# Attention inside a fused block: the high part of k on VectorE, and one maximum for two heads

## What was changed

The rounded copy of k, `kTh`, goes from ScalarE (`k_copy`) to VectorE (`k_high`). On VectorE it stands between the two `inverse_sums`, and `k_low` and `q_low` change places: `q_low` now comes last, behind the odd probT eviction and `k_low`. The two banks of a unit become one tensor of 1,024 columns, and one reduction takes the four maxima of both heads (two heads, two blocks of rows) in place of two of 512 columns. The exps of both heads wait for it.

```diff
-        SC = [[ctx.enter_context(nc.psum_tensor(f"SC{i}{h}", [P, 512], F32)) for h in range(2)] for i in range(2)]
+        SCORES = [ctx.enter_context(nc.psum_tensor(f"SC{i}", [P, 1024], F32)) for i in range(2)]
+        SC = [[t[:, h * 512:(h + 1) * 512] for h in range(2)] for t in SCORES]
...
-            def k_copy(b, s):
-                k = step_of(b, s)
-                act.wait_ge(k_ps, k + 1)
-                if not is_step0(b, s):
-                    act.wait_ge(scores_ps, 4 * k)
-                nc.scalar.activation(kTh[:], k_bank(b, s)[:], ACT.Copy).then_inc(k_hi, 1)
-
             def exps(b, u, h):
                 g = at(b, u)
-                act.wait_ge(bias_ready, 2 * g + h + 1)
+                act.wait_ge(bias_ready, g + 1)
...
                     if valid(nb) and not is_step0(b, s):
                         q_copy(nb, ns)
-                        k_copy(nb, ns)
...
+            def k_high(b, s):
+                k = step_of(b, s)
+                dve.wait_ge(k_ps, k + 1)
+                if not is_step0(b, s):
+                    dve.wait_ge(scores_ps, 4 * k)
+                nc.vector.tensor_copy(kTh[:], k_bank(b, s)[:]).then_inc(k_hi, 1)
+
...
             def maxima(b, u):
-                for h in range(2):
-                    dve.wait_ge(scores_ps, 2 * at(b, u) + h + 1)
-                    nc.vector.tensor_reduce(
-                        nbias[u % 4][:, 2 * h:2 * h + 2], SC[u % 2][h][:].rearrange("p (c k) -> p c k", c=2),
-                        AX.X, ALU.max, negate=True).then_inc(bias_ready, 1)
+                dve.wait_ge(scores_ps, 2 * at(b, u) + 2)
+                nc.vector.tensor_reduce(nbias[u % 4][:], SCORES[u % 2][:].rearrange("p (r k) -> p r k", r=4),
+                                        AX.X, ALU.max, negate=True).then_inc(bias_ready, 1)
...
                     if valid(b):
                         inverse_sums(b, 2 * s)
+                    if valid(nb):
+                        k_high(nb, ns)
                     if is_step0(b, s):
+                        k_low(0, 1)
                         q_low(0, 1)
-                        k_low(0, 1)
                     if valid(b):
                         inverse_sums(b, 2 * s + 1)
-                    if valid(nb) and not is_step0(b, s):
-                        q_low(nb, ns)
                     if valid(tb):
                         probT_odd(tb, 2 * ts)
                     if valid(nb) and not is_step0(b, s):
                         k_low(nb, ns)
+                        q_low(nb, ns)
...
+            k_high(0, 0)
+            k_low(0, 0)
             q_low(0, 0)
-            k_low(0, 0)
```

More of the change, by code:

```diff
@@ L836, in batch @@
                                 q_copy(0, 1)
-                                k_copy(0, 1)
                     if valid(nb) and not is_step0(b, s):
                         q_copy(nb, ns)
-                        k_copy(nb, ns)
                     if valid(tb):
@@ L892, in _ @@
             q_copy(0, 0)
-            k_copy(0, 0)
             v_copy(0, 0)
```

## The computation

```python
def _L0_attn_ref(x, w_q, w_k, w_v, w_o):          # 16 heads of 64
    scale = 1.0 / jnp.sqrt(64.0)
    q = jnp.einsum('bsd,hdk->bhsk', x, w_q)
    k = jnp.einsum('bsd,hdk->bhsk', x, w_k)
    v = jnp.einsum('bsd,hdk->bhsk', x, w_v)
    scores = jnp.einsum('bhqk,bhmk->bhqm', q, k) * scale
    weights = jax.nn.softmax(scores, axis=-1)
    z = jnp.einsum('bhqm,bhmk->bhqk', weights, v)
    z = jnp.transpose(z, (0, 2, 1, 3)).reshape(b, s, h * dk)
    return x + jnp.einsum('bse,ed->bsd', z, w_o)

x = x + 0.5 * _L0_ffn_ref(_layernorm(x), ...)
x = x + _L0_attn_ref(_layernorm(x), ...)
x = x + 0.5 * _L0_ffn_ref(_layernorm(x), ...)
```

## Where the time went without the edit

| | |
|---|---|
| median of 3 runs | 738.69 us (737.77 to 740.9) |
| profiled execution, its time / its span | 737.66 us / 735.9 us |
| busy share of the span | TensorE 93%, VectorE 71%, ScalarE 72%, GpSimd 51% |
| granted TensorE clock, mean; in the steps from 391 to 467 us | 0.95; 1.00 |
| mean of nine windows of 8.4 us from 391.4 us on | TensorE busy 8.38 us, VectorE 6.74, ScalarE 7.20, GpSimd 4.26 |
| one maximum over 512 columns (L997), mean | 684 ns, 256 of them |
| kTh copy on ScalarE (L780), mean from 190 to 650 us | 639 ns |
| qTl, kTl, zl (L987, L992, L1019), odd probT (L1013), mean | 692, 681, 681, 683 ns |

### Profiler output for the unedited kernel

The page is one execution under the profiler, slowest core; times in us unless marked ns, Lnnn a source line. Parts: engine busy times, 40 slices in busy tenths (PEclk is TensorE's granted clock), DMA queues, the critical chain, the costliest instruction groups (busy, mean ns, idle before and its releaser), DMA issues.

```text
span 735.9 us, 16019 instructions
## 1 busy us (share of the span) xinstructions
PE 685.0 (93%) x5506; PEld 539.7 (73%) x5506; DVE 523.4 (71%) x1394; ACT 526.2 (72%) x1601; POOL 372.3 (51%) x254
## 2 busy tenths in 40 slices
PE   5881998999999999999999999999999999999893
PEld 3840976777777777777777777777777777786493
DVE  6870535867888788778878787888778777875351
ACT  2660325798888888887888888888888888884131
POOL 4676352445444474646446654644474546444243
PEclk9565899899999999999999999999999999999897
DMA  9972250000000000010001000100000000000230
GB/s 257 322 245 65 69 175 16 16 15 2 1 1 1 28 33 2 1 31 31 1 1 48 6 1 2 38 2 1 17 10 1 2 16 7 1 2 19 75 87 26
DMA packets 37519, 30.78 MB, mean 42 GB/s; under 512 B 3994, under 2 KB 34413, under 8 KB 37440
## 3 DMA queue, kind: packets, MB, share of 16 engines
q1 hardware_dynamic: 32192, 23.14, 10.9%
q0 software_dynamic: 4096, 5.94, 2.4%
q10 hardware_dynamic: 1152, 0.69, 0.3%
HBM read 15.40 MB, written 18.97 MB: 47 GB/s over the span
## 4 chain that ended last, share of the span: by engine, by line
PE 79%; POOL 5%; DVE 5%; issue 4%; DMA 4%; ACT 2%; POOLq 0%; DVEq 0%; SPq 0%; ACTq 0%
PE Z L1295 15%; PE PT L1267 15%; PE SC L1252 13%; PE SC L1235 6%; PE SC L1236 4%; PE SC L1237 4%; POOL disp L364 4%; PE PJ L1309 2%; PE PJ L1313 2%; PE PJ L1310 2%; PE SC L1275 2%; PE SC L1277 2%; PE SC L1276 2%; PE PJ L425 2%; ACT shared L790 2%
## 5 line engine op out<-in xcount | busy, mean ns | idle before, releaser
L665 POOL TENSOR_TENSOR shared<-shared,rsum 128x1024 f32<-128x1024 f32 x128 | 239.9, 1894 | 211.6 <-DVE rsum L1006 211.6
L790 ACT ACTIVATE shared<-SC,nbias 128x256 f32<-128x256 f32 x512 | 234.7, 481 | 67.1 <-DVE nbias L997 67.1
L997 DVE TENSOR_REDUCE nbias<-SC 128x2 f32<-128x512 f32 x256 | 160.3, 684 | 9.6 <-PE SC L1252 8.7
L1267 PEld LDWEIGHTS PT<-ident,shared 128*128 128x128 f32 x1008 | 117.4, 141 | 20.3 <-issue 5.0
L1267 PE MATMUL PT<-ident,shared 128*128 128x128 f32 x1008 | 131.5, 274 | 0.0
L790 ACT ACTIVATION_READ_ACCUMULATOR shared<-SC,nbias 128x1 f32 x512 | 109.2, 213 | 0.0
L1013 DVE COPY X<-PT 128x512 f32<-128x512 f32 x125 | 85.4, 683 | 5.1 <-PE PT L1267 5.0
L800 ACT ACTIVATE X<-PT 128x512 f32<-128x512 f32 x125 | 80.0, 640 | 11.6 <-PE PT L1267 11.6
L1252 PE MATMUL SC<-kTh,qTh 64*128 64x256 f32 x512 | 79.5, 306 | 0.4 <-DVE yTl L979 0.2
L1006 DVE RECIPROCAL rsum<-sums 128x4 f32<-128x4 f32 x128 | 22.7, 177 | 73.4 <-ACT shared L790 73.4
L1252 PE MATMUL SC<-kTh,qTl 64*128 64x256 f32 x512 | 72.8, 280 | 0.0
(11 more groups left out here) (230 smaller groups left out, 1443.6 us busy)
## 6 DMA issues: line engine op xcount, KB each, us to landing
disp<-empty SPq DMA_DIRECT2D x8, 516.0 KB, 6.6
wqk<-disp SPq DMA_DIRECT2D x12, 258.0 KB, 2.8
X<-in_x_dram SPq DMA_DIRECT2D x4, 512.0 KB, 7.7
ewo<-in_wo_dram SPq DMA_DIRECT2D x8, 256.0 KB, 7.7
x_dram<-shared SPq DMA_DIRECT2D x4, 512.0 KB
X<-in_wi_dram SPq DMA_DIRECT2D x8, 256.0 KB, 6.5
shared<-x_dram SPq DMA_DIRECT2D x8, 256.0 KB, 3.1
out_dram<-r_row SPq DMA_DIRECT2D x7, 256.0 KB, 2.5
```

The source lines that it names most:

```text
L665: nc.gpsimd.tensor_tensor(v, v, bc(rsum[q][:], SEQ), ALU.mult).then_inc(prob_ready, 1)
L790: ins = nc.scalar.activation(prob[u % 4][:, h, c, :], SC[u % 2][h][:, c * SEQ:(c + 1) * SEQ], ACT.Exp, bias=nbias[u % 4][:, k:k + 1], accu ...
L997: nc.vector.tensor_reduce(nbias[u % 4][:, 2 * h:2 * h + 2], SC[u % 2][h][:].rearrange("p (c k) -> p c k", c=2), AX.X, ALU.max, negate=True ...
L1267: ins = nc.tensor.transpose(banks[h][:, j * SEQ + c * P:j * SEQ + (c + 1) * P], prob[u % 4][:, h, c, j * P:(j + 1) * P], ident[:])
```

## Expected

The prediction took TensorE alone to bound the attention steps, with room on VectorE. Gain at the transposes, loss at k and loss in first and last steps summed to -2 + 4 + 1 = +3 us: 741.0 us, range 736.5 to 746.0.

## Measured

Slower: a run takes 0.65% more time than it did.

| | before | after |
|---|---|---|
| median | 738.69 us (5 runs, 737.32 to 740.9) | 743.25 us (5 runs, 741.98 to 744.21) |
| ratio, 95% interval | | 1.0065 (1.0050 to 1.0079) |
| profiled execution / span | 737.66 / 735.9 us | 741.98 / 740.2 us |
| TensorE, VectorE, ScalarE busy | 93%, 71%, 72% | 93%, 75%, 67% |
| granted TensorE clock, 112 to 151 us; 151 to 650 us | 0.91; 1.00 | 1.00; 1.00 |

The kernel became slower by 4.6 us, and the interval of the ratio leaves out 1. All times are medians of runs that agree within some 0.6%; one run of 1332.9 us, of the kernel with a whole output matmul between q and k, stands apart for a reason not known, and its median leaves it out.

What follows compares the result with a forecast made beforehand.

Steps and rivals of the forecast that it cites:

- within half a per cent: Whole kernel: time stays within half a per cent of the kernel before; chance 0.52.
- the second likeliest case: Whole kernel: slower, outside the case of within half a per cent; chance 0.38.
- one term, the gain: Second transposes of the attention steps: their wait for the evictions goes, about 2 us gained in all.
- TensorE bounds the steps, VectorE has room: 64 attention steps of about 8.4 us: waits run through TensorE alone; VectorE is busy 6.7 us of a step.
- The long maximum makes about 1.22 us and sends the exps back by 0.53 us: VectorE's maxima: 1,024 columns take about 1.22 us against 0.684 us for 512; exps move back 0.53 us.
- The load of k is late by 0.17 us and its matmul loses 0.05 to 0.1 us, that of q escapes: Projections on TensorE: k's load starts at 404.00, not 403.83; 3 to 6 us lost over 60 steps; q just escapes.
- The second transposes (those of the step's second sequence, unit 1) no longer wait, 2 us gained: Attention steps: the transposes' wait for evictions, in 12 of 47 steps, costs 0.12 us of chain; about 2 us gained.
- end later by about what k_copy took: ScalarE: later exps are made up for by the k copy that left, so qTh and next scores keep their time.
- First and last steps lose about 1 us: First and last attention steps, which run on chains of exps: about 1 us lost.
- -2 + 4 + 1 = +3: Whole kernel: transposes gain 2 us, k matmul loses 4, first and last steps lose 1; slightly slower.

## Review

### Why the prediction was right in its direction and short in its size

The forecast was 741.0 us (736.5 to 746.0), a little slower, with "within half a per cent" as the likeliest case. Measured were 743.25 us against 738.69, 0.65% slower, so the second likeliest case came. The direction and the mechanism of the loss held; the size was short, since one term, the gain, was not there. The total stayed inside a range that is wide enough for that.

The main cause: one maximum over both heads holds back the first exp by 0.56 us, TensorE's list reaches the k projection before the exps have freed its bank, and the first matmul of k loses 0.08 us in every step. With the two maxima put back and only the copy of k and the order around it changed the kernel took 734.7 us, 8.5 us less than with both parts (ratio to before 0.9942, 0.9923 to 0.9961). In the two profiled executions 5.5 us of that lie in 58 steps of attention. The rest isn't located: of the runs of each kernel the profiled one was the slowest there (737.09 us) and the fastest with the change (741.98 us).

Point by point:

- **TensorE bounds the steps, VectorE has room.** Right. VectorE took over a copy of 0.69 us a step and was busy 75% of the span in place of 71%; with that part alone the 58 steps became shorter by 1.9 us.
- **The long maximum makes about 1.22 us and sends the exps back by 0.53 us.** Right: 1.221 us on average, and the first exp starts 2.30 us after the first load of the scores in place of 1.74. 512 columns more cost 1.221 - 0.684 = 0.54 us, 1.05 ns a column. The Trainium skill ("Vector Engine (DVE) Microarchitecture Reference", Measured stream behaviour on trn2) has 1.04 ns for a column and about 75 ns for each instruction in a row of them, measured on streams of integers. The trace agrees: by these figures an estimate for 512 columns is 0.61 us, and the second of a pair of 512 columns came 0.60 us behind the first. Joining two such instructions saved little of VectorE, which had time to spare: all the maxima kept it busy for 160.3 us before and 152.1 after, 0.06 us a unit. It lets one reader wait for the other's half.
- **The load of k is late by 0.17 us and its matmul loses 0.05 to 0.1 us, that of q escapes.** Right, with a load a little later than said: it starts 0.80 us after that of q and not 0.58, so 0.22 us late; its first matmul takes 0.32 us of the chain and not 0.24; the wait in front of q stays at 0.38 us. (By the end of the second exp, 402.51 + 0.53 + 0.05, q could have loaded from 403.09 on; 403.11 was given.) Over 58 steps the chain's pieces of the projections' first matmuls grew by 4.26 us, where 3 to 6 were given.
- **The second transposes (those of the step's second sequence, unit 1) no longer wait, 2 us gained.** This step failed. They still wait 12 times in 400 us (3.4 us of weight load in place of 4.1). The chain won 0.62 us there, and the steps in which they wait, 13 of 58, did not become shorter (8.38 us before, 8.39 after). What holds these transposes, by the times, is the even eviction on ScalarE (head 0), which must empty their first bank, and not the odd one on VectorE: before, the transposes' load came at 407.10, 0.12 us after the even eviction had ended and before the odd one did (407.33). In four kernels in which they waited the load came 0.72 to 0.74 us behind the start of the even eviction, which was 6.61 us after the scores in the earliest and 6.72 in the latest. Before (start, duration, engine, line):

```profile
405.40 0.60 ACT L773 ACTIVATE qTh<-SC 128x512 fp32r<-128x512 f32 x1
...
405.88 0.62 ACT L780 ACTIVATE kTh<-SC 128x512 fp32r<-128x512 f32 x1
...
406.36 0.62 ACT L800 ACTIVATE X<-PT 128x512 f32<-128x512 f32 x1
...
406.65 0.68 DVE L1013 COPY X<-PT 128x512 f32<-128x512 f32 x1
...
407.10 0.86 PEld L1267 LDWEIGHTS PT<-ident,shared 128*128 128x128 f32 x8 [0.33 <-issue]
```

After:

```profile
407.96 0.61 ACT L774 ACTIVATE qTh<-SC 128x512 fp32r<-128x512 f32 x1
...
408.44 0.62 ACT L794 ACTIVATE X<-PT 128x512 f32<-128x512 f32 x1
...
409.17 0.86 PEld L1265 LDWEIGHTS PT<-ident,shared 128*128 128x128 f32 x8 [0.28 <-issue]
```

ScalarE's list is in order. Behind the late exps qTh starts 0.50 us later against the scores (6.15 us after their first load, 5.65 before), and the k copy that left had held the list for 0.48 us; so the even eviction starts 6.63 us after the scores (408.44 - 401.81) where it had started 6.61 after them (406.36 - 399.75). The Trainium skill ("PSUM — Partial Sum Buffer", Engine vs sequencer instructions) calls ScalarE's queue strictly first in, first out; the trace agrees, with the even eviction 0.48 us behind the start of the copy in front of it in both kernels. The prediction spent the time of the copy twice: once as a gain at the transposes, and once to make up for the late exps ("end later by about what k_copy took"). It also said that qTh would keep its time, which it doesn't, since it stands ahead of the copy that left. With the copy moved and the exps left where they were, the even eviction started 6.12 us after the scores, the wait at the transposes was gone from the view of waits, and the 13 steps went from 8.38 to 8.24 us, 1.74 us in all: the gain was there, close to the 2 us given, and the other half of the change ate it.
- **First and last steps lose about 1 us.** Nearly: the first scores came 0.62 us later, the last steps took 0.69 us more.
- **The sum.** -2 + 4 + 1 = +3 was given, which is 741.7 us from the median before, and 741.0 was named. The profiled execution has -0.62 + 4.26 + 0.62 + 0.69 in the attention, less 0.41 in the first steps, where its granted clock was 1.00 in place of 0.91, and less 0.24 behind the attention: a span longer by 4.3 us. By the medians it is 4.6 us.

What the prediction didn't ask is what each half does alone. The k move alone is worth 3.6 us (734.7 against 738.3), the joint maximum alone costs 22.3 us (760.63 against 738.3): there the exps' delay goes through the copy of q on ScalarE to VectorE's list and the next maxima, and TensorE's share of the chain of waits falls to 36%. Both together cost 4.6. The halves don't add, since the one frees the time on ScalarE that the other uses up.

The wait at k isn't all of what the joint maximum costs. Of the 5.5 us in 58 steps between the change and the k move alone, 3.6 lie in the 45 steps that lose 0.08 us at k, and 1.9 in the 13 steps in which VectorE's statistics stand between the maxima: there the even eviction, late by the exps' delay, sets the step at 8.39 us whatever happens at k. With half an output matmul put between q and k, so that TensorE worked in its wait, the kernel took 741.76 us (ratio 1.0050, 1.0032 to 1.0067): k went at plain pace, but in those 13 steps TensorE waited at the second transposes instead (1.02 us for 0.87) and nothing came back. With a whole matmul there it took 743.18 us. With the joint maximum for unit 1 only, which leaves k its plain pace, it took 739.84 us (ratio 1.0022, 1.0011 to 1.0033), and the same 13 steps lost 3.4 us against the k move alone. The division holds for the profiled executions; the 3 us by which the medians differ beyond 5.5 are in none of it.

### What to carry to other kernels

Where the bounding engine hardly waits, write down for each of its waits how long the release had been there already (here 0.35 us for k: the exp ended at 403.42 us, a load that waits for an exp came 0.06 us behind it after the change, this one came at 403.83), and compare every delay that a change makes upstream with it (0.56 us here, and the load came 0.22 us late). Count the time that a change frees on an engine once only: what makes up for a delay there is no gain elsewhere. Joining two instructions of an engine that has time to spare saved 0.06 us a unit here and made the reader of the first result wait 0.56 us more for the second; do it where nobody waits for the first. Time a change's halves one by one: here one was a gain of 3.6 us, hidden by the other.

### What the runs showed of the hardware that was not expected

- The same reduction of 1,024 columns started 1.12 us after the scores, and not 1.05, in the kernel in which the other unit's maxima were two instructions; the 0.07 us came back in full at k (0.39 us for its first matmul, 0.32 with the change), and its 58 steps took 3.45 us more than with the change. What makes it is open.
- TensorE's granted clock in the first attention steps (112 to 151 us) was 0.91 in the profiled execution before and 1.00 in the one after, with the same matmuls: a projection matmul took 0.43 us of the chain around 130 us before (1.2 GHz) and 0.24 us in all later steps (2.4 GHz). Shortly before the fall, which the pace of the matmuls puts at 126.4 us, TensorE had waited 2.3 us in front of v for ScalarE's exps; after the change it waited 2.4 us in the same place and the clock stayed. The traces of the other six kernels have 0.91 in this stretch four times and 0.96 twice. So it is not shown that the change made the difference.
